# Output projection, norm and query/key products as one stream of tiles; split factors from weight norms; values kept in SBUF

**Trace summary.** How to read it: one execution, slowest core, us unless ns; L and a number is a source line. 1 busy time by engine, 2 the same in 40 slices (tenths; PEclk the granted TensorE clock), 3 DMA queues, 4 the chain that set the end, 5 groups by cost and what they waited for, 6 DMA issues and landing times. The chain is left out here.

```text
span 2453.7 us, 70415 instructions
## 1 busy us (share of the span) xinstructions
PE 2231.2 (91%) x30569; PEld 1304.4 (53%) x30569; DVE 1669.6 (68%) x2554; ACT 1183.9 (48%) x2106; POOL 1029.7 (42%) x624
## 2 busy tenths in 40 slices
PE   3998988999999985998997999999985899999999
PEld 2555654555555564554753555555564455555554
DVE  4766777998799444766677998799636655555554
ACT  1010125777777831110124777777842555555554
POOL 1856003777577862657002777577863000000000
PEclk9999998999999996999998999999996899999999
DMA  5001244110100054001234210110045413223130
GB/s 134 1 1 53 68 158 125 38 27 22 32 22 14 9 169 121 1 1 54 68 119 133 65 30 22 26 25 17 8 139 182 110 64 106 74 85 106 54 98 16
DMA packets 157960, 159.39 MB, mean 65 GB/s; under 512 B 46590, under 2 KB 153862, under 8 KB 156134
## 3 DMA queue, kind: packets, MB, share of 16 engines
q1 hardware_dynamic: 145984, 145.07, 20.2%
q10 hardware_dynamic: 11658, 9.74, 1.4%
HBM read 108.91 MB, written 45.65 MB: 63 GB/s over the span
## 5 line engine op out<-in xcount | busy, mean ns | idle before, releaser
L1227 ACT ACTIVATE probs<-banks 128x512 f32<-128x512 f32 (+1 forms) x1300 | 707.3, 580 | 183.5 <-PE banks L1317 117.9
L1181 POOL TENSOR_TENSOR pairs<-probs 128x1024 f32<-128x1024 f32 (+1 forms) x288 | 654.6, 2281 | 256.5 <-ACT probs L1227 206.2
L1239 DVE TENSOR_REDUCE top<-banks 128x3 f32<-128x1536 f32 (+5 forms) x364 | 576.4, 1583 | 132.3 <-PE banks L1286 64.5
L1317 PE MATMUL banks<-q_terms,k_terms 97*32 97x256 f16 (+1 forms) x10384 | 471.9, 268 | 13.1 <-issue 5.7
L1336 PE MATMUL banks<-probs,values 128*32 128x256 f32 (+2 forms) x5792 | 399.7, 352 | 4.2 <-ACT sums L1212 2.6
L1317 PEld LDWEIGHTS banks<-q_terms,k_terms 97*32 97x32 f16 x10384 | 233.8, 95 | 221.2 <-ACT probs L1227 108.6
L418 POOL TENSOR_TENSOR scores<-biased,nmask 112x1008 f32<-112x1008 f32 x112 | 234.2, 2105 | 167.9 <-DVE biased L514 112.3
L1842 PE MATMUL banks<-xs,w_sb 128*128 128x448 f16 x1344 | 274.7, 355 | 7.2 <-DVE xs L1770 5.3
L1864 PE MATMUL banks<-hid,w_sb 128*128 128x448 f16 x1344 | 272.4, 353 | 0.0
L1240 DVE TENSOR_REDUCE top<-banks 128x1 f32<-128x512 f32 (+5 forms) x364 | 226.4, 622 | 0.0
L1782 DVE SCALAR_TENSOR_TENSOR weighed<-gel,up_h,comb_b 128x896 f32<-128x896 f32 x112 | 129.0, 1152 | 142.9 <-ACT gel L1677 142.5
(11 more groups left out here) (182 smaller groups left out, 2518.5 us busy)
## 6 DMA issues: line engine op xcount, KB each, us to landing
comb_b<-comb_rows SPq DMA_DIRECT2D x14, 1792.0 KB
base<-in_x SPq DMA_DIRECT2D x6, 1568.0 KB, 14.4
q_terms<-parts SPq DMA_DIRECT2D x144, 64.0 KB
keys<-in_x SPq DMA_DIRECT2D x4, 1568.0 KB, 8.7
stream_rows<-tiles SPq DMA_DIRECT2D x2, 3136.0 KB, 14.9
parts<-split SPq DMA_DIRECT2D x56, 112.0 KB, 2.9
v_rows<-v_tile SPq DMA_DIRECT2D x56, 112.0 KB, 2.8
tiles_again<-stream_rows SPq DMA_DIRECT2D x14, 448.0 KB, 9.1
```

The costliest lines, as they stand in the source:

```text
L1181: pool.tensor_tensor(pairs[:, n % PAIRS, :, 0:w], probs[:, step % STEPS, :, 0:w], probs[:, (step + 1) % STEPS, :, 0:w], ALU.add).then_inc( ...
L1227: act.activation(probs[0:keys, step % STEPS, h:h + heads, at:w], scores_at(ps[ST[slot[u] % len(ST)]], s, j, heads), ACT.Exp, scale=rate).t ...
L1239: dve.tensor_reduce(top[0:rows, r % 2, 0:HC - 1, kb], banks[0:rows, TRIO:TRIO + HC - 1, 0:w], AX.X, ALU.max).then_inc(max_done, 1)
L1317: mm = pe.matmul(bank[lane:lane + span, col + at:col + w], k_terms[c][:, h + k, 128 * tile + lane:128 * tile + lane + span], q_terms[:, b, ...
```

**Timings so far.**

| | before |
|---|---|
| median of 3 runs | 2454.22 us (2453.38 to 2457.1) |
| profiled execution, its own time | 2455.51 us |
| its span | 2453.7 us |
| PE busy | 2231.2 us (91%) |
| DVE busy | 1669.6 us (68%) |
| ACT busy | 1183.9 us (48%) |
| POOL busy | 1029.7 us (42%) |
| mean granted clock of TensorE | 0.957 |

**Task.**

```python
x = x + _L0_conv_ref(_gn(x), ...)          # ends with: einsum('oc,bchw->bohw', proj_w, out) + proj_b
t = _to_tokens(x)
t = t + _L1_attn_ref(_ln_t(t), ...)        # begins with: qkv = x @ w_qkv + b_qkv; q, k, v = split(qkv)
t = t + _L1_ffn_ref(_ln_t(t), ...)         # att = softmax(causal(q k^T / sqrt(32))); y = att v
x = _from_tokens(t, x)
```

**Modification.** The projection moves out of the neighbourhood block into `project_qkv`, where TensorE takes groups of four tiles: project a group, then transpose the group two before it. VectorE adds the bias, takes the statistics and normalises group by group. The two scale factors come from the weights' column norms and the largest bias, an upper bound on |q| and |k| for normalised rows, so they are known before the products; they are multiplied into the weights. Each product is then split right out of PSUM: ScalarE writes the high half, VectorE the low one. `full` and its maxima are gone. The values come after the products, in 25 tiles of 128 keys, and stay in SBUF for the attention. x is read again into the buffer that later holds the values, without a wait for the scores. The store of the residual rows is cut into seven.

```diff
-            sp.wait_ge(s_ready, ITEMS)
             for c in range(CC):
                 sp.dma_start(x_again[:, c, :], x[bass.ds(image * CH + c * 128, 128), :]).then_inc(xres_in, 16)
...
+            pool.wait_ge(w_in, 64)
+            pool.tensor_tensor(squares[:], w[:, :, 0:2 * CH], w[:, :, 0:2 * CH], ALU.mult).then_inc(squares_done, 1)
...
+                if g == NS - 1:
+                    for kind in range(2):
+                        act.wait_ge(chain, 4)
+                        each = w[:, :, kind * CH:(kind + 1) * CH]
+                        act.activation(each, each, ACT.Copy, scale=factors[:, kind:kind + 1]).then_inc(w_up, 1)
...
-                act.activation(hi[kind][:, c, cols], full[:, kind, c, cols], ACT.Copy, scale=factors[:, kind:kind + 1]).then_inc(hi_done, 1)
+                act.wait_ge(qk_ready, m + 1)
+                act.activation(hi[kind][:, c, cols], ps[m % 4][:, 0:SUP], ACT.Identity,
+                               bias=qkb_up[:, kind * CC + c:kind * CC + c + 1], scale=1.0).then_inc(hi_done, 1)
...
-                    dve.tensor_scalar(full[:, kind, c, cols], ps[m % 4][:, 0:SUP], qkb[:, kind * CC + c:kind * CC + c + 1],
-                                      SCALE if kind == 0 else 1.0, ALU.add, ALU.mult).then_inc(full_done, 1)
...
-                    dve.tensor_reduce(largest[:, kind, k:k + 1], full[:, kind, c, cols], AX.X, ALU.max,
-                                      apply_absolute_value=True).then_inc(largest_done, 1)
...
-                dve.scalar_tensor_tensor(out=split[:, m % 4, :], in0=full[:, kind, c, cols], scalar=factors[:, kind:kind + 1],
-                                         in1=hi[kind][:, c, cols], op0=ALU.mult, op1=ALU.subtract).then_inc(lo_done, 1)
+                dve.scalar_tensor_tensor(out=lo[:, kind, c, cols], in0=ps[m % 4][:, 0:SUP], scalar=qkb_up[:, kind * CC + c:kind * CC + c + 1],
+                                         in1=hi[kind][:, c, cols], op0=ALU.add, op1=ALU.subtract).then_inc(lo_done, 1)
...
+                dve.tensor_tensor(values[0:n, m, :], ps[4 + m % 4][0:n, 0:CH], vb_row[0:n, :], ALU.add).then_inc(v_evac, 1)
...
+            pe.wait_ge(xres_in, 16 * CC)
+            pe.wait_ge(proj_in, 32)
+            for g in range(NS):
+                project(g)
+                if g == 1:
+
+                    pe.wait_ge(ones_set, 1)
+                    pe.wait_ge(squares_done, 1)
+                    for k in range(CC):
+                        mm = pe.matmul(ps[7][:, 0:2 * CH], ones[:], squares[:, k, :], start=(k == 0), stop=(k == CC - 1))
+                    mm.then_inc(norms_ready, 1)
+                if g > 1:
+                    turn(g - 2)
+            turn(NS - 2)
+            pe.wait_ge(w_up, 2)
+            for m in range(4):
+                multiply(m)
+            turn(NS - 1)
+            for m in range(4, UNITS):
+                multiply(m)
```

More of the change, by code:

```diff
@@ L209, in hybrid_kernel @@
         base = loop.enter_context(nc.sbuf_tensor("base", [128, CC, TOK], F32))
+        rows = loop.enter_context(nc.sbuf_tensor("rows", [128, KT, CH], F32))
+        x_again = rows[:].rearrange("p k c -> p (k c)")[:, 0:CC * TOK].rearrange("p (c t) -> p c t", c=CC)
         halves = base[:].rearrange("p c t -> p (c t)").bitcast(F16).rearrange("p (k c t) -> p k c t", k=2, c=CC)
@@ L228, in hybrid_kernel @@
         with nc.Fori(0, IMAGES) as image:
-            with nc.sbuf_tensor("tiles", [128, NT, CH], F32) as tiles:
-                neighbourhood_layer(image, xn=base, x_first=x_first, tiles=tiles, x=x, qkv0_t=qkv0_t, qkv0_b=qkv0_b, proj0_t=proj0_t, proj0_b=proj0_b,
+            with ExitStack() as both:
+                tiles = both.enter_context(nc.sbuf_tensor("tiles", [128, NT, CH], F32))
+                wproj = both.enter_context(nc.sbuf_tensor("wproj", [128, CC, CH], F32))
+                pb_row = both.enter_context(nc.sbuf_tensor("pb_row", [128, CH], F32))
+                proj_in, xres_in = sem("proj_in"), sem("xres_in")
+                neighbourhood_layer(image, x_again=x_again, wproj=wproj, pb_row=pb_row, proj_in=proj_in, xres_in=xres_in, xn=base, x_first=x_first, tiles=tiles, x=x, qkv0_t=qkv0_t, qkv0_b=qkv0_b, proj0_t=proj0_t, proj0_b=proj0_b,
                                     group_in=group_in, nmask_in=nmask_in, bias_rows=bias_rows, tb_rows=tb_rows,
@@ L233, in hybrid_kernel @@
                                     const_set=const_set, const_in=const_in, tables_out=tables_out, tables=TABLES, **args)
-                project_qkv(q_hi=q_hi, k_hi=k_hi, tiles=tiles, exp_scale=exp_scale, w_qkv=w_qkv, b_qkv=b_qkv, parts=parts,
-                            stream_rows=stream_rows, v1_rows=v1_rows, **args)
-            causal_attention(q_hi=q_hi, k_hi=k_hi, banks=banks, exp_scale=exp_scale, v1_rows=v1_rows, parts=parts, causal_q=causal_q,
+                project_qkv(x_again=x_again, wproj=wproj, pb_row=pb_row, proj_in=proj_in, xres_in=xres_in, values=rows, q_hi=q_hi, k_hi=k_hi, tiles=tiles, exp_scale=exp_scale, w_qkv=w_qkv, b_qkv=b_qkv, parts=parts,
+                            stream_rows=stream_rows, **args)
+            causal_attention(values=rows, q_hi=q_hi, k_hi=k_hi, banks=banks, exp_scale=exp_scale, parts=parts, causal_q=causal_q,
                              causal_k=causal_k, late_in=late_in, late=LATE, unit_row_in=unit_row_in, recip_rows=recip_rows, **args)
@@ L278, in border_views, with neighbourhood_layer @@
     ]
-def neighbourhood_layer(image, xn, x_first, nc, sem, ps, ident, ident_b, eps, wide, stats, tiles, x, qkv0_t, qkv0_b,
+def neighbourhood_layer(image, x_again, wproj, pb_row, proj_in, xres_in, xn, x_first, nc, sem, ps, ident, ident_b, eps, wide, stats, tiles, x, qkv0_t, qkv0_b,
                         proj0_t, proj0_b, group_in, nmask_in, bias_rows, tb_rows, lr_rows, corner_rows,
@@ L285, in neighbourhood_layer @@
     ITEMS = CC * NT
-    NV = 6
+    NV = 5
     XB = LEVELS * WS
@@ L314, in neighbourhood_layer @@
         nmask = sb("nmask", [128, NT * WCOLS + NC], BF16)
[L315 to L324, removed]
+        group = biased[:, 0, 0:128]
+        raw = biased[:, 1, 0:CC * 7 * 6].rearrange("p (c j s) -> p c j s", c=CC, j=7)
+        chan = biased[:, 1, 96:96 + 2 * CC].rearrange("p (c s) -> p c s", c=CC)
+        gmean = biased[:, 1, 100:102]
+        dev = biased[:, 1, 102:104]
+        dev2 = biased[:, 1, 104:106]
+        spread = biased[:, 1, 106:108]
+        std = biased[:, 1, 108:110]
+        rstd = biased[:, 1, 110:112]
         tiles_flat = tiles[:].rearrange("p a b -> p (a b)")
@@ L352, in _ @@
         def _(sp):
-            sp.dma_start(group[:], group_in).then_inc(w_in, 16)
+            sp.dma_start(group, group_in).then_inc(w_in, 16)
             row = qkv0_b[2 * CH:3 * CH].rearrange("(a c) -> a c", a=1)
@@ L579, in _ @@
                     take_out(c * NT + i)
[L581 to L590, removed]
         @block.tensor
         def _(pe):
-            pe.wait_ge(w_in, 16 * 5)
+            pe.wait_ge(w_in, 16 * 3)
             pe.wait_ge(chan_done, CC)
-            pe.matmul(ps[6][:, 0:CC], group[:], chan[:, :, 0], start=True, stop=True).then_inc(gm_ready, 1)
+            pe.matmul(ps[6][:, 0:CC], group, chan[:, :, 0], start=True, stop=True).then_inc(gm_ready, 1)
             pe.wait_ge(dev_done, 3)
-            pe.matmul(ps[7][:, 0:CC], group[:], dev[:], start=True, stop=True).then_inc(gm_ready, 1)
+            pe.matmul(ps[7][:, 0:CC], group, dev[:], start=True, stop=True).then_inc(gm_ready, 1)
             pe.wait_ge(xn_ready, CC)
@@ L676, in _, with project_qkv @@
                     weigh_values(c * NT + i)
[L677 to L694, removed]
+def project_qkv(x_again, wproj, pb_row, proj_in, xres_in, values, q_hi, k_hi, nc, sem, ps, ident, ident_b, eps, wide, stats, tiles, exp_scale,
+                w_qkv, b_qkv, parts, stream_rows):
     with ExitStack() as mem:
@@ L705, in project_qkv @@
         rstd = sb("rstd1", [128, NT])
[L706 to L715, removed]
+        GT = SUP // PT
+        t_raw = sb("t_raw", [128, NT, 6])
+        xhat = sb("xhat", [128, 2 * GT, CH])
+        lo = sb("lo_halves", [128, 2, CC, TOK], F16)
+        b_row = sb("b1_row", [128, 2 * CH])
+        squares = sb("squares", [128, CC, 2 * CH])
+        ones = sb("ones1", [128, 128])
+        norm, most_bias, bound, inverse, factors = (sb(f"{name}1", [128, 2]) for name in ("norm", "most_bias", "bound", "inverse", "factors"))
+        longest = sb("longest1", [128, 2])
+        bounds = sb("bounds1", [128, 1])
+        qkb_up = sb("b1_qk_up", [128, 2 * CC])
+        p_ready, p_done, ts_done, agg_done = sem("b_p_ready"), sem("b_p_done"), sem("b_ts_done"), sem("b_agg_done")
         w_in, std_done, rstd_done, xhat_done = sem("b_w_in"), sem("b_std_done"), sem("b_rstd_done"), sem("b_xhat_done")
         turned, turned_evac, stream_out = sem("b_turned"), sem("b_turned_evac"), sem("b_stream_out")
[L719 to L724, removed]
```

(199 more changed lines are left out.)

20 lines of the change are left out of this document (4 added, 16 removed).

**Predicted.** The prediction took the stretch before the attention to become one stream bound by TensorE: terms of 111.6 us plus 1, 3, 4 and 1.5 gave 121 instead of 140.3 us per image, 39 us for two: 2415 us, range 2405 to 2429.

**Effect.** New time over old: 0.9769, so faster.

The changed kernel takes 2398.6 us (median of 4 runs, 2396.21 to 2400.73), beside 2455.35 us for the kernel before in the same comparison: a ratio of 0.9769, 95% interval 0.9752 to 0.9786. The forecast was 2415 us, with 2405 as its lower end.

The account below looks back on a forecast made before the run.

Parts of the forecast that it names:

- the path and the direction: Neighbourhood layer's end to attention's first matmul: bound by TensorE, 140.3 to 121 us; 19 to 20 us per image saved, all on the path.
- The values (21.7 us): Value products after the products: 25 tiles of 512 columns at 0.87 us, at the projection's rate, hence 21.7 us per image.
- The products (42.2 us for 28 units): Products stage before the attention: 1.51 us a unit as before the change, 42.2 us per image.
- the terms ahead of them: Before the products: projection 36.4 us, transposes at most 9.6, norms' columns 1.7, slow start 3, waits on weights 4.
- the attention itself should change little: Attention behind the stretch: claimed nearly unchanged, with no saving in the sum.
- the transposes: TensorE's transposes of the normalised tiles, in the stream before the products: at most 9.6 us per image.
- TensorE mostly stands still while VectorE normalises: Between projection and products in the kernel before: TensorE mostly idle during VectorE's normalising, 9.60 us for 28 tiles.
- The forecast's way to the other side: In the stream, VectorE and TensorE take turns: some 33 us added per image, about 2481 us; chance of slower 0.03.

**Why the kernel got faster, and why the forecast was too small.**

**The main cause.** Before the change the scale factors came from the largest products, so nothing could be split until all products were done. The split then fell into the stage of the values, and VectorE set its pace: 0.68 us for a split and 0.42 for a value eviction, one of each for 28 tiles, in all 27.9 us busy from 331.99 on, with the last eviction at 364.2 us. The timeline of VectorE of the kernel before shows it, and that of TensorE, which waits for VectorE's evictions of the values:

```profile
336.63 0.42 DVE L831 TENSOR_TENSOR v_tile<-banks,vb_row 112x256 f32<-112x256 f32 x1
336.96 0.68 DVE L826 SCALAR_TENSOR_TENSOR split<-full,factors,base 128x448 f16<-128x448 f32 x1
337.55 0.42 DVE L831 TENSOR_TENSOR v_tile<-banks,vb_row 112x256 f32<-112x256 f32 x1
337.89 0.68 DVE L826 SCALAR_TENSOR_TENSOR split<-full,factors,base 128x448 f16<-128x448 f32 x1
...
357.78 3.90 PE L861 MATMUL banks<-w_qkv,wide 128*112 128x256 f32 x16 [0.43 <-DVE v_tile L831]
```

and TensorE in the kernel after:

```profile
324.88 21.89 PE L896 MATMUL banks<-w_qkv,wide 128*128 128x256 f32 x100
```

With factors known from the weights, the split runs under the products, which TensorE bounds at 1.51 us a unit, and the values run at TensorE's pace, 21.9 us instead of 29.7; with the shorter idle time behind them, values to attention fell from 37.3 to 22.7 us per image. With the values put back through DRAM, the interleaving taken out and x read late as before, so that the early factors and the split out of PSUM are left, the kernel took 2423.0 us instead of 2453.6: 30.6 of about 56 us. That kernel also has the values in 25 tiles instead of 28, which by an estimate from the 0.22 us of a value matmul is worth 2.6 us per image; no run separates it. The second cause is the values' stay in SBUF: with only the trip through DRAM put back, the kernel took 2420.8 us instead of 2398.6. In the profile of that run the value stages' ends are 4.3 us longer and the attention 13.3 us, of the 17.3 us that its span is longer.

**Right: the path and the direction.** The forecast held that the stretch between the neighbourhood layer and the attention would become bound by TensorE and that blocks in a row pass all of that gain on. That stretch fell from 140.3 to 118.2 us in the first image, where 121 was forecast; in the second from 141.2 to 117.9. Together that is 45.4 us, where 39 were forecast; by itself this would have left the time within the forecast's range. The values (21.7 us) were sized well, 21.89 us busy. The products (42.2 us for 28 units) took 42.11 us with all stages in sequence, but 46.8 us in the interleaved kernel. That the sum came near was in part luck: what the products lost, the terms ahead of them had to spare (54.7 us in the forecast, 48.3 measured).

**Wrong: "the attention itself should change little".** This is the step that put the time below the range. The attention fell from 505.8 to 500.5 us and from 506.8 to 500.5: 11.6 us. The forecast put the attention at nothing and gave no reason, though the change takes the value loads out of its start. With the values in DRAM, the 2 KB row that the first scores need took 4.90 us from issue to use instead of 2.54, and TensorE idled 3.24 us; a later wait for a row of reciprocals cost it 2.59 us more. Storing the values without loading them left these waits out and took 2409.1 us in its one run; loading them as well 2420.8. TensorE's wait before the first scores is 2.6 to 3.3 us in both images of the kernel before and of both versions with the values put back through DRAM, and at most 1.0 us in the three that do not load them. In one version, with the values through DRAM, the stages in sequence and x read late, the trace names that row as what it waited for, for 3.29 us. The Trainium skill says in DMA: Bandwidth & Descriptors, section "Issuing engines are not separate DMA queues", that transfers from ScalarE's and SyncE's queues end up on the same 16 DMA engines and interleave. The traces agree as far as they go: the first value loads stood in ScalarE's queue, the row that took 4.90 us in SyncE's.

**Mis-sized: the transposes.** They were put at up to 9.6 us, the time that they took at VectorE's pace. In the stream a group of four holds TensorE for 0.77 us, from 249.06 to 249.83 for example; the last two take 1.38 and 0.93, so that all seven come to about 6.2 us, 3.4 less than the forecast's term. The first image's stretch beat its forecast by 2.8 us in all.

**Wrong: that TensorE mostly stands still while VectorE normalises, so that a stream has much to fill.** In the 52.8 us of projection and normalisation of the kernel before it was busy for 47.9, if at a mean clock of 0.90. Around the normalisation itself it idled 4.44 us before the transposes and 0.45 behind them; in between, it transposed at VectorE's pace, 9.60 us for 28 tiles. With all stages in sequence the changed kernel took 2398.55 us, the same as interleaved. What the stream saves ahead of the products, 4.1 us per image, it loses in them: 0.93 us for the last group's transposes, a wait of 1.93 behind them, and about 1.9 us because 3.5 us ran at half clock. The forecast's way to the other side, that turn-taking adds 33 us per image, did not come about: VectorE's 34.8 us in the stretch ahead of the products ran beside 45.4 us of TensorE's within 48.3.

**What to carry to other kernels.**

A scale that is found from the data splits a stage in two and pushes all work that needs it behind the last product; a bound that is known beforehand lets that work run under the products. Ask this first, since here the early factors and the split that they allow were worth 30.6 us, while the interleaving beside them was worth nothing. A loss of clock costs most where TensorE sets the pace: in the interleaved kernel 3.5 us at half clock cost 1.9 us in the products, and with all stages in sequence 3.4 us of it fell into transposes that VectorE paced, where they cost about 0.3 us (an estimate: 19 matmuls in 3.40 us at half clock, 26 in the 4.30 us behind them). When a large load or store goes, look for the small transfers that were held up by it, and for the clock behind the waits that go with them.

**What the runs showed of the hardware that was not expected.**

A short wait can cost twice. TensorE idled 2.92 us instead of 0.77 at the start of the attention in a version that also stored the values to DRAM, and no other wait of note grew in its first 20 us. Yet its granted clock stood at 0.67 instead of 0.88 in the second ten of them, and the whole attention took 2 to 3 us more, with TensorE busy for 488 instead of 485 us with the same 11,734 matmuls. That the idle time is the reason was not tested by itself, but the two go together in every trace: in the eight starts of the attention with 2.92 us of idling or more, the first ten us stand at 0.50 to 0.52, and in the four with 0.77 or 0.78 us at 0.60 to 0.77.

Likewise, after two idle times of 1.20 and 1.66 us with transposes between them, the clock was granted at 0.52 for 3.5 us of full work (half is 1.2 GHz, the lower of the two levels). The wait alone does not tell: a little later in the same kernel TensorE idled 1.93 us behind another group of transposes, and its clock stayed at 1.00:

```profile
286.00:288.60 2.60, 0.77 (x8) 0.55 (x6) 0.65 (x2) 2.37 (x7) 0.00 (x0) 1.00 0.00 0
289.50:291.00 1.50, 1.50 (x5) 0.76 (x4) 0.91 (x2) 0.50 (x1) 0.00 (x0) 1.00 0.86 315
```
